# Causal attention: the first head group runs from the shortest to the longest query block

### What does this kernel compute?

```python
scores = jnp.einsum('bhqd,bhkd->bhqk', q, k) / jnp.sqrt(jnp.float32(HEAD_DIM))
causal = jnp.tril(jnp.ones((t, t), dtype=bool))
scores = jnp.where(causal[None, None], scores, -jnp.inf)
attn = jax.nn.softmax(scores, axis=-1)
out = jnp.einsum('bhqk,bhkd->bhqd', attn, v)
```

### Which lines change?

In the causal layer the 8 units of the first head group go from block 0 (1 chunk) up to block 7 (8 chunks); groups 1 to 3 go down as before. Each unit of the first group also hosts the first 8 maxima of the unit after the next one. The maxima of the first unit of group 1 are hosted by units 6 (8 of them) and 7 (56), and no longer spread over six units. Before the loop stand the 8 maxima of block 0, in place of the 64 of block 7. Keys and values of the first group are awaited by pieces of 512 tokens, each where it is first used; the queries of unit 1 and the placing of the first maxima are issued after the second piece, ahead of the other six. The next group's keys are loaded from unit 5 on, where they were loaded from unit 1 on.

```diff
+    def rising(u):
+        return causal and u < NQB
...
     def queries(u):
-        return NQB - 1 - u % NQB
+        return u if rising(u) else NQB - 1 - u % NQB
...
-    ahead = [0 if u + 2 >= UNITS or causal and u % NQB >= NQB - EARLY else
+    ahead = [8 if rising(u) else
+             0 if u + 2 >= UNITS or causal and u % NQB >= NQB - EARLY else
              round(len(maxima(u + 2)) * SEAM / (keys(u) * GH)) for u in range(UNITS)]
     before = 0 if causal else round(len(maxima(1)) * SEAM / (NT * GH))
     hosted = [[(u + 1, i) for i in range(ahead[u - 1] if u else before, len(maxima(u + 1)))
-               if u + 1 < UNITS and ((u + 1) % NQB or not causal)] +
+               if u + 1 < UNITS and ((u + 1) % NQB or not causal or rising(u))] +
               [(u + 2, i) for i in range(ahead[u])] for u in range(UNITS)]
-    for first in range(NQB, UNITS, NQB) if causal else ():
+    for first in range(2 * NQB, UNITS, NQB) if causal else ():
...
+        v_first = [core.sem(f"{pre}v_first_{i}") for i in range(NQB)]
...
                 load_queries(0)
                 for piece in range(NQB):
-                    load_keys(0, piece, k_first[piece])
-                load_queries(1)
-                place_max(-1, 0)
+                    load_keys(0, piece, k_first[piece], v_first[piece])
+                    if piece == 1:
+                        load_queries(1)
+                        if rising(0):
+                            place_max(-1, 0)
+                if not rising(0):
+                    place_max(-1, 0)
...
-                    more = u % NQB == 1 and group + 1 < GROUPS
+                    more = u % NQB == (5 if rising(u) else 1) and group + 1 < GROUPS
...
+                keys_here, values_here = set(), set()
+
+                def first_keys(w, i):
+                    piece = maxima(w)[i][2]
+                    if w < NQB and piece not in keys_here:
+                        keys_here.add(piece)
+                        pe.wait_ge(k_first[piece], 96)
...
-                    if u % NQB == 0:
-                        pe.wait_ge(v_got[par_of(u)], V_LANDED * (u // NQB // 2 + 1))
+                    if u % NQB == 0 and u:
+                        pe.wait_ge(v_got[par_of(u)], V_LANDED * ((u // NQB + 1) // 2))
...
+                            first_keys(w, i)
                             take_max(i, w, max_number[w, i], max_number[w, i] % 2)
...
+                                if v < NQB and kt // QT not in values_here:
+                                    values_here.add(kt // QT)
+                                    pe.wait_ge(v_first[kt // QT], 16)
```

More of the change, by code:

```diff
@@ L1088, in _, with load_keys @@
             def _(sp):
-                def load_keys(group, piece, got):
+                def load_keys(group, piece, got, values_got):
                     par = group % 2
@@ L1099, in load_keys @@
                     sp.dma_start(V[:, par, piece * QT:(piece + 1) * QT], v_dram[toks, cols].rearrange("(k p) n -> p k n", p=P)
-                                 ).then_inc(v_got[par], 16)
+                                 ).then_inc(values_got, 16)
                 def load_queries(u):
@@ L1137, in _ @@
                         for piece in range(NQB):
-                            at = place[u][plan[u].index(("score", LAG + 2 + 3 * piece, 0))]
+                            at = place[u][plan[u].index(("score", LAG + 2 + (2 if rising(u) else 3) * piece, 0))]
                             sp.wait_ge(scored, at + 2)
-                            load_keys(group + 1, piece, k_got[(group + 1) % 2])
+                            load_keys(group + 1, piece, k_got[(group + 1) % 2], v_got[(group + 1) % 2])
                     if u + 1 < UNITS:
@@ L1177, in _ @@
                         pe.wait_ge(q_got[slot_of(1)], 96)
-                    elif w == 0 and (i == 0 or maxima(0)[i][2] != maxima(0)[i - 1][2]):
-                        pe.wait_ge(k_first[maxima(0)[i][2]], 96)
+                    first_keys(w, i)
                     take_max(i, w, n, n % 2)
@@ L1205, in _ @@
                                 pe.wait_ge(q_got[slot_of(w)], 96 * (1 + loads_before(w)))
-                                if w % NQB == 0:
+                                if w % NQB == 0 and w:
                                     pe.wait_ge(k_got[par_of(w)], K_LANDED * ((w // NQB + 1) // 2))
+                            first_keys(w, i)
                             take_max(i, w, max_number[w, i], max_number[w, i] % 2)
```

### Where does the old version spend its time?

The page is one execution under the profiler, slowest core; times in us unless marked ns, Lnnn a source line. Parts: engine busy times, 40 slices in busy tenths (PEclk is TensorE's granted clock), DMA queues, the critical chain, the costliest instruction groups (busy, mean ns, idle before and its releaser), DMA issues. The chain is left out here.

```text
span 5256.2 us, 101772 instructions
## 1 busy us (share of the span) xinstructions
PE 4934.2 (94%) x42036; PEld 2008.4 (38%) x42036; DVE 4492.9 (85%) x5080; ACT 3774.7 (72%) x7189; POOL 311.8 (6%) x482
## 2 busy tenths in 40 slices
PE   7799999999999489878999999999999999999998
PEld 5333333433333255543333333333333333333343
DVE  5879889889876489759999999999999999999346
ACT  3378778787786322224888888888888888888853
POOL 5000000000000011130000000000000000000030
PEclk9699999999998699987999999999999999999999
DMA  6110010010000100060100001000010000000000
GB/s 205 39 43 8 11 43 11 8 43 11 11 7 8 25 12 13 22 209 15 43 8 5 5 5 43 8 5 5 17 31 8 5 5 8 8 4 5 9 1 32
DMA packets 138010, 131.30 MB, mean 25 GB/s; under 512 B 61579, under 2 KB 96267, under 8 KB 137547
## 3 DMA queue, kind: packets, MB, share of 16 engines
q1 hardware_dynamic: 137546, 124.80, 8.2%
HBM read 76.75 MB, written 46.66 MB: 23 GB/s over the span
## 5 line engine op out<-in xcount | busy, mean ns | idle before, releaser
L1273 DVE TENSOR_REDUCE att_mx<-ps 128x2 f32<-128x1024 f32 (+2 forms) x3200 | 3739.9, 1192 | 282.0 <-PE ps L1159 198.6
L1256 ACT ACTIVATE att_probs<-ps 128x512 f32<-128x512 f32 (+3 forms) x6400 | 3384.5, 583 | 609.0 <-PE ps L1197 298.4
L1222 PE MATMUL ps<-att_probs,att_V 128*17 128x256 f32 (+1 forms) x25088 | 1966.5, 388 | 0.3
L1197 PE MATMUL ps<-att_Q,K 50*128 50x512 f32 (+3 forms) x6400 | 1697.0, 495 | 42.4 <-ACT att_probs L1256 19.5
L1159 PE MATMUL ps<-K,att_Q 48*128 48x512 f32 (+2 forms) x6400 | 1396.4, 414 | 93.4 <-DVE att_mx L1273 54.6
L1197 PEld LDWEIGHTS ps<-att_Q,K 50*128 50x128 f32 x6400 | 660.8, 186 | 1403.5 <-ACT att_probs L1256 1274.7
L1222 PEld LDWEIGHTS ps<-att_probs,att_V 128*17 128x17 f32 x25088 | 425.5, 96 | 1061.1 <-issue 595.1
L1159 PEld LDWEIGHTS ps<-K,att_Q 48*128 48x128 f32 x6400 | 656.4, 194 | 175.4 <-DVE att_mx L1273 122.1
L1084 POOL TENSOR_SCALAR_AFFINE_SELECT att_probs<-att_probs 128x512 f32<-128x512 f32 x128 | 81.3, 635 | 1535.9 <-ACT att_probs L1256 1535.9
L1527 PE MATMUL ps<-wguT,mlp_xqT 128*128 128x512 f32 (+1 forms) x384 | 159.9, 567 | 0.5 <-DVE mlp_h L1635 0.2
L1726 POOL MEMSET mix_power<- 128x1 f32 x1 | 0.1, 98 | 2647.7 <-POOLq L131 2647.7
(11 more groups left out here) (221 smaller groups left out, 2328.5 us busy)
## 6 DMA issues: line engine op xcount, KB each, us to landing
att_Q<-qhi_scratch SPq DMA_DIRECT2D x256, 64.0 KB, 2.3
K<-khi_scratch SPq DMA_DIRECT2D x256, 64.0 KB, 2.3
v_scratch<-proj_vpad SPq DMA_DIRECT2D x16, 544.0 KB, 3.0
att_V<-v_scratch SPq DMA_DIRECT2D x64, 136.0 KB, 2.4
att_Q<-qlo_scratch SPq DMA_DIRECT2D x128, 64.0 KB, 2.3
K<-klo_scratch SPq DMA_DIRECT2D x128, 64.0 KB, 2.3
proj_x<-in_L_attn_x SPq DMA_DIRECT2D x8, 512.0 KB, 5.6
qhi_scratch<-proj_qhipart SPq DMA_DIRECT2D x16, 256.0 KB, 3.5
```

Source lines behind the costliest of these rows:

```text
L1197: mm = pe.matmul(ring(at)[:, lo:QB], K[rows, par_of(u), j, kt * P:(kt + 1) * P], Q[rows, slot_of(u), j, lo:QB], start=True, stop=True)
L1222: mm = pe.matmul(ps[VW * h:VW * h + HV, 6, lo:(part + 1) * (QB // 2)], V[:, par_of(v), kt, HV * h:HV * (h + 1)], probs[:, (n_key[v] + kt) ...
L1256: act.activation(probs[:, (n_key[u] + kt) % PBUFS, column(h), lo:QB], ring(at)[:, lo:QB], ACT.Exp, scale=SCALE).then_inc(emptied, 1)
L1273: dve.tensor_reduce(mx[:, min(u % NQB, 1), :, j, qt, c], ps[:, 2 + 2 * pair:4 + 2 * pair, 0:max_width(u, i) // 2], AX.X, ALU.max).then_inc ...
```

### How long did it take before?

| what | value |
|---|---|
| time, median of 3 runs | 5248.4 us |
| the profiled execution's own time | 5257.91 us |
| its span | 5256.2 us |
| PE (TensorE matmul) busy | 4934.2 us, 94% |
| DVE (VectorE) busy | 4492.9 us, 85% |
| ACT (ScalarE) busy | 3774.7 us, 72% |
| granted TensorE clock, mean | 0.949 of full speed |
| L1273, reductions of the maxima, both layers | 3739.9 us busy, x3200 |
| L1256, exponentials, both layers | 3384.5 us busy, x6400 |
| L1197, scores, both layers | 1697.0 us busy, x6400 |
| L1159, matmuls of the maxima, both layers | 1396.4 us busy, x6400 |

### What was expected?

VectorE was taken to set the pace ahead of the causal attention's loop, and TensorE to bound the loop, VectorE close behind. Terms of -63, +25 and +9 us gave -29 us, 5219 us; predicted 5220 us, range 5203 to 5240.

### What happened to the run time?

New time over old: 0.9971, so close to no change.

Over 20 runs each, the changed kernel took 5244.04 us (median, 5214.9 to 5256.41) and the kernel before 5255.64 us (5236.66 to 5270.11). The ratio is 0.9971, with a 95% interval of 0.9957 to 0.9984: faster by 0.29%, some 15 us (the two medians lie 11.6 us apart). The prediction stood on the first median of before, 5248.4 us, and asked for 28 us, with a range that ended at 5240 us.

What follows compares the result with a forecast made beforehand.

Steps and rivals of the forecast that it cites:

- Removed, forecast 63 us: Ahead of the causal attention's loop: 56 maxima go, at 1.13 us each, 63 us, all on the path.
- The first group's loop, forecast +37 us: First group's loop: 64 more maxima at 0.44 us of TensorE each, 28 us, plus 9 us in unit 0.
- the key pieces keep ahead of their use: Loads of the first group: key pieces arrive before they are used; no time was put for waits.
- The first unit, forecast 27 us: Unit 0, 24 maxima for 16 scores: VectorE's pace, 15 us plus 12 us, against about 18 before; 9 us more.
- The second unit "near balance": Unit 1 of the first group: 24 maxima for 32 scores, near balance; no extra time was put for it.
- VectorE "has room on average": First group's loop: 352 reductions at 1.10 us are 389 us, against a loop of about 405 us.
- The second group, forecast -3.5 us: Second group's loop: 8 maxima fewer, at 0.44 us of TensorE each; later groups stay as they are.
- The base: The time before the change from which the forecast was counted: 5248.4 us, the first median of before.
- The rival that would have ended slower: Short units at clock 0.50 double some 45 us of TensorE work, stalls add 30 us; about 5265 us; slower by over 0.3%: 0.04.

Runs made afterwards that it cites:

- the dip of 30 us: Changed kernel with every group falling again and group 1's first unit spread over six units, only the waits by piece and earlier unit 1 queries left: 1.0008 of before.
- light reductions: Kernel before, with reductions of maxima hosted by the first group's units reading only 64 columns of each bank: 5233.94 us in one run, beside 5245.96 us before.

### Why was the prediction right in its direction and wrong in its size?

The change made the kernel 0.29% faster, about 15 us, where 28 us were forecast. It takes 63.6 us away ahead of the loop and puts 47.7 us into the first group's loop, where 37 were forecast; the main cause of the missing gain is 10.9 us that one late load of queries cost there. Point by point:

**Removed, forecast 63 us: right.** Before the change, 64 maxima were taken with nothing beside them, at VectorE's pace of 1.13 us each and at half clock. From the attention's first load to the first placing of maxima it took 80.95 us before and 17.32 us after.

**The first group's loop, forecast +37 us, measured +47.7 us: the term that was mis-sized.** The forecast added 28 us of TensorE work for 64 more maxima (0.44 us each) and 9 us for the crowded first unit, and put nothing for waits on loads: it said that the key pieces keep ahead of their use, and left the queries out. The keys and values did keep ahead, and the queries did not. The first unit now hosts maxima of the unit after the next one, so it needs that unit's queries at once, and SyncE issues them only at 166 us, behind six pieces of keys and values that nobody needed yet. TensorE waited 6.8 us for them. With those queries loaded ahead of the key pieces the loop fell by 10.9 us, from 427.8 to 416.9 us: 5.7 us in the first unit and 5.0 us in the second, since the granted clock rose earlier (a mean of 0.86 in the second unit in place of 0.61). That leaves +36.8 us, against the 37 that were forecast, so the loop missed its forecast by this one wait and the clock behind it. The diff shows it to anyone who follows the first unit's hosted maxima back to their DMA.

**The first unit, forecast 27 us: right once that wait is gone.** It took 32.6 us, and 26.9 us with the early queries. That VectorE sets its pace is true in part. With the early queries and the reductions cut to 64 columns a bank it took 23.6 us, and there TensorE, at a clock of 0.50, was busy 19.00 of 21 us. With the clock raised to 1.00 by filler matmuls it took 28.3 us, but the fillers filled 14.03 us of it. The forecast put 16 of the unit's 24 maxima into the first four score slots; 15 stand there and one stands two slots on, which changes nothing in the sum.

**The second unit "near balance": wrong.** Its 22.3 us of before became 35.7 us. The balance was worked out at full clock, and the clock was at 0.50 until about 204 us. With early queries it still took 30.7 us.

**VectorE "has room on average" (389 us of 405): true, and of little use.** Its reductions took 377.69 us of the 428 us of the loop, yet its pace was paid for. TensorE waited 16.0 us for reductions in the loop, in 36 waits, where it had waited 3.1 us before. With the reductions cut to 64 columns a bank, the loop of the falling order fell by 8.1 us and that of the rising order (with the early queries) by 24.0 us, 15.9 us apart. In the five units whose clock was the same with whole and with cut reductions the two orders lay 15.0 us apart. So about 16 us of what the rising order adds are VectorE's, and they lie in units that seem bound by TensorE, busy 50.24 of 52 us in one.

**The total of 37 us came out by luck.** The forecast made it of 28 us for TensorE and 9 us for VectorE. With VectorE mostly out of the way the two orders lay 20.9 us apart in place of 28, and VectorE added 15.9 in place of 9: two errors of 7 us that cancel. TensorE's busy time agrees with the smaller price: it was 21.4 us longer in the rising order there (381.78 against 360.35 us). Why 64 more maxima cost less than 0.44 us each was not tried. The clock is no ready reason, since in that pair of runs it was at 0.50 for most of the time up to 197 us in the rising order, and in the falling one only for the first 14 us of the loop and from about 366 to 375 us.

So the 47.7 us divide into 10.9 us (late queries and the clock behind them), 15.9 us (VectorE's pace) and 20.9 us (TensorE's work for the added maxima, and the rest). The first comes from one edit. The second is the difference of two edits, good to a few us because the clock moved with them, and the third is what remains. All rest on one profiled execution of each kernel.

**The second group, forecast -3.5 us: not seen.** It took 384.35 us before and 387.5 us after. It has 8 maxima fewer, but both executions have stretches of 12 us and more at a clock of 0.50 in it, at different places. Such dips move the time of a group by several us and hide a term of this size.

**The base.** The 5220 us were counted from 5248.4 us, the median of 3 runs; over 20 runs the kernel before took 5255.64 us. Those 7 us are no fault of a step, but they matter, since the time of 5244.04 us lies only 4 us above the forecast range of 5203 to 5240: the gain between the medians, 11.6 us, counted from 5248.4 us gives 5236.8 us, inside the range. The kernel with the early queries, whose loop had the forecast length, took 0.9951 of the time before, a median of 5233.52 us.

The rival that would have ended slower, with half clock through the short units and engines that stall each other, did act in part: the clock was at 0.50 until 204 us and 16 us went to VectorE's pace. Together this was too small to outweigh the 63.6 us.

The Trainium skill says of this clock, in "TensorE: Matmul & The Clock Gate", section "What's actually happening", that the array is throttled by default and that activity releases the throttle. The traces here agree: the granted clock was 0.50 or 1.00 wherever a window held no change, and it rose only once TensorE had work close together, in the kernel before at 222 us, 14 us into its loop.

### What carries over to other kernels?

When work is moved earlier, or hosted further ahead, every operand of it moves too: follow each one back to the DMA that brings it, and to what stands ahead of that DMA in its queue. A gain that comes from filling an idle stretch is to be priced at the clock of that stretch and by unit, not by the average of the loop; two engines that are both over nine tenths busy cost each other time although neither is full. Where a few us are in question, compare placings inside one stretch of the trace, since the clock's dips elsewhere move the whole by more.

### What did the hardware show that was not expected?

- Filler matmuls raised the granted clock to 1.00 by 150 us, at the start of unit 0, where it was at 0.50 until 172 us without them, and it did not last. In the 4 us from 170 to 174 us TensorE was busy for 1.67 us, the clock fell to 0.50 at about 173 us and stayed there for some 30 us, although TensorE was busy 20.70 of the 22 us from 176 to 198 us. So the early clock did not reach unit 1, which took 35.5 us with the fillers and 30.7 us without; that the gap at the seam brought it down is read from the order of the windows, and no run closed the gap alone.
- The seams between units in the kernel before do the same at times. From 362 to 366 us TensorE was busy 1.93 of 4 us, and then the clock was 0.50 until about 382 us with TensorE busy all the time:

```profile
362.00:364.00 2.00, 1.31 (x20) 0.43 (x12) 2.00 (x2) 0.51 (x3) 0.80 (x2) 1.00 0.22 49
364.00:366.00 2.00, 0.62 (x4) 0.53 (x5) 0.27 (x1) 0.00 (x0) 0.00 (x0) 0.85 0.31 91
366.00:368.00 2.00, 2.00 (x8) 0.80 (x4) 1.23 (x1) 1.79 (x4) 0.00 (x0) 0.50 0.37 112
...
380.00:382.00 2.00, 2.00 (x14) 0.84 (x14) 1.23 (x1) 0.69 (x2) 0.00 (x0) 0.50 0.00 0
382.00:384.00 2.00, 2.00 (x17) 0.88 (x16) 1.27 (x3) 1.75 (x4) 0.00 (x0) 0.88 0.00 0
```

  The same seam costs 56.0 us for its unit here, 61.2 us with the dip of 30 us and 52.5 us with a shorter dip and light reductions. The changed kernel's runs spread over 5214.9 to 5256.41 us, and those with the higher mean clock are the shorter ones (5214.9 us at 0.960, 5256.41 us at 0.950).
